# Opening of a graph-attention kernel: x by column halves, a semaphore for the weights, score rows by one transpose, x2 behind chunk 0's adjacency

**Profile.** How to read it: one execution, slowest core, us unless ns; L and a number is a source line. 1 busy time by engine, 2 the same in 40 slices (tenths; PEclk the granted TensorE clock), 3 DMA queues, 4 the chain that set the end, 5 groups by cost and what they waited for, 6 DMA issues and landing times.

```text
span 747.5 us, 16765 instructions
## 1 busy us (share of the span) xinstructions
PE 681.4 (91%) x7040; PEld 552.2 (74%) x7040; DVE 525.4 (70%) x866; ACT 527.9 (71%) x745; POOL 221.9 (30%) x237
## 2 busy tenths in 40 slices
PE   1740899899999999999999999999999999999985
PEld 1610799899899999999999999999984444545542
DVE  1539996999999899899899989989877011111112
ACT  1439999999999998999898999899632233232213
POOL 1309023316535254652851440522412000000000
PEclk9966899999999999999999999999999999999998
DMA  8949999602961960990690200010015103333001
GB/s 199 141 40 96 212 106 180 104 2 109 117 73 54 173 73 15 190 95 2 182 110 7 58 16 2 2 30 2 2 38 216 30 14 141 141 140 135 10 11 28
DMA packets 35549, 61.65 MB, mean 82 GB/s; under 512 B 4500, under 2 KB 26260, under 8 KB 33940
## 3 DMA queue, kind: packets, MB, share of 16 engines
q0 software_dynamic: 18432, 16.79, 24.8%
q1 hardware_dynamic: 17040, 43.79, 19.6%
q10 hardware_dynamic: 8, 0.07, 0.0%
HBM read 94.11 MB, written 16.84 MB: 148 GB/s over the span
## 4 chain that ended last, share of the span: by engine, by line
PE 71%; ACT 18%; SPq 4%; DMA 3%; issue 2%; DVE 1%; DVEq 0%; ACTq 0%
PE ps L578 25%; PE ps L588 23%; ACT ring L688 16%; PE ps L627 15%; PE ps L609 6%; DMA eps_all<-in_L_gnn_eps_dram 2%; PE ps L617 2%; ACT parts L695 1%; DMA s_rows<-parts 1%; SPq L377 1%; SPq L378 1%; SPq L372 1%; SPq L379 1%; SPq L369 0%; ACT parts L715 0%
## 5 line engine op out<-in xcount | busy, mean ns | idle before, releaser
L688 ACT ACTIVATE ring<-s_all,dbig 128x512 fp8e4<-128x512 f32 x590 | 432.0, 860 | 24.4 <-PE ps L578 24.4
L578 PE MATMUL ps<-parts,ring 128*128 128x132 f16 x4096 | 415.3, 222 | 23.3 <-DVE parts L926 20.1
L588 PE MATMUL ps<-parts,maskT 128*128 128x260 f16 x2048 | 393.2, 273 | 0.2 <-issue 0.2
L578 PEld LDWEIGHTS ps<-parts,ring 128*128 128x128 fp8e4 x4096 | 324.6, 97 | 52.1 <-issue 24.7
L985 DVE TENSOR_SCALAR ring<-s_all,dneg 128x512 uint8<-128x512 f32 x434 | 226.1, 613 | 18.6 <-PE ps L578 18.6
L588 PEld LDWEIGHTS ps<-parts,maskT 128*128 128x128 fp8e4 x2048 | 161.4, 97 | 0.4 <-issue 0.4
L964 DVE TENSOR_TENSOR ring<-ring,maskT 128x2048 int32<-128x2048 int32 x64 | 151.3, 2365 | 6.6 <-ACT ring L688 6.6
L1094 DVE TENSOR_TENSOR sums<-ps,xs 128x512 f32<-128x512 f32 x8 | 5.5, 692 | 134.7 <-PE ps L617 134.7
L448 POOL DMA_DIRECT2D mask<-in_adj_dram x128 | 76.6, 620 | 72.8 <-DVE maskT L865 41.5
L627 PE MATMUL ps<-maskT,mask 128*128 128x512 fp8e4 x384 | 89.6, 387 | 0.0
L805 ACT ACTIVATE s_all<-ps,bias 128x512 f32<-128x512 f32 x48 | 33.0, 687 | 62.4 <-PE ps L609 62.4
(11 more groups left out here) (109 smaller groups left out, 349.9 us busy)
## 6 DMA issues: line engine op xcount, KB each, us to landing
mask<-in_adj_dram POOLq DMA_DIRECT2D x128, 128.0 KB, 17.3
mask_words<-maskT SPq DMA_DIRECT2D x6, 2048.0 KB, 7.8
maskT<-mask_words SPq DMA_DIRECT2D x4, 2048.0 KB, 9.1
s_all<-s_rows SPq DMA_DIRECT2D x7, 1024.0 KB, 15.3
ring<-mask_words SPq DMA_DIRECT2D x2, 2048.0 KB, 11.2
xs<-in_x_dram SPq DMA_DIRECT2D x4, 512.0 KB, 8.7
ring<-in_L_gnn_x_dram SPq DMA_DIRECT2D x4, 512.0 KB, 15.0
x_sums<-sums SPq DMA_DIRECT2D x8, 256.0 KB, 10.8
```

What stands on the lines that cost most here:

```text
L578: mm = pe.matmul(ps[:, bank, at:at + HB], ringf8[:, c % RING, h, cols, k], head_parts[:, c * K + k, h], start=(c == 0 and k == 0 and (h == ...
L588: mm = pe.matmul(ps[:, 2 * t + 1, HB:HB + width], maskTf8[:, par, c, cols, k], z_x2_part[:, c * K + k, r, 0:width], start=False, stop=done ...
L688: return act.activation(ringf8[:, c % RING, h, :, k], s_all[:, par, h, :], ACT.Relu, bias=dbig[:, c * K + k, h:h + 1], scale=STEP_GAIN, sa ...
```

**Old kernel.**

- median of 3 runs: 750.4 us (747.76 to 750.54)
- profiled execution, its own time: 749.65 us
- its span: 747.5 us
- PE busy: 681.4 us (91%)
- DVE busy: 525.4 us (70%)
- ACT busy: 527.9 us (71%)
- POOL busy: 221.9 us (30%)
- granted TensorE clock, mean: 0.973

**Task.**

```python
# x, x2: 4096 x 128; adj: 4096 x 4096 of 0 and 1; H = 4 heads of FH = 32
hp = (x @ W).reshape(n, H, FH)
s = einsum('nhf,hf->hn', hp, a[:, :FH]);  d = einsum('nhf,hf->hn', hp, a[:, FH:])
e = leaky_relu(s[:, :, None] + d[:, None, :], 0.2)
attn = softmax(where(adj > 0, e, -inf), axis=2)
x = layernorm(x + elu(einsum('hij,jhf->ihf', attn, hp)))
# then two 3-layer networks over neighbour sums
def conv(v, eps, W, b):
    h = (2 + eps) * (adj @ v)
    for i in range(3): h = relu(h @ W[i].T + b[i])
    return h
out = layernorm(x + concat(conv(x, eps1, W1, b1), conv(x2, eps2, W2, b2)) @ Wm.T + bm)
```

**Modification.** x is loaded in two column halves with a semaphore each, and its transposes and the chunk 0 scores follow by halves. The weights move ahead of x2 on the queue, with a semaphore of their own; bias, bm and eps come later. The scores d and s are kept in two tiles; s of all rows is turned by one PE transpose, copied by DVE, and stored, in place of 8 matmuls of 512 columns (16 in the trace) and two ACT copies. x2 gets another buffer (the one of xT, which the adjacency of chunk 1 overwrites), is loaded when chunk 0's adjacency has landed, and is scaled and split during steps 1 to 3 of chunk 0; its product for the first three steps is made at the end of chunk 0. The adjacency loads of chunk 1 wait for x2's second part. The transposes of chunk 0's mask are spread between other DVE work.

```diff
-X2_FROM = 0
+X2_FROM = 3
-        s_dram = nc.dram_tensor("s_rows", [H, N], F32).ap()
+        s_dram = nc.dram_tensor("s_rows", [NC, H, K, P], F32).ap()
-        x2raw = flat_ring[:, RING * H * CH - NT * F:].rearrange("p (t f) -> p t f", f=F)
+        x2raw = xT.rearrange("p (t f) -> p t f", f=F)
 @block.sync
-            for b in (0, 2, 1, 3):
-                sp.dma_start(xs[b * Q:(b + 1) * Q, :, :]..., x_v[b]).then_inc(x_landed, 16)
+            for half in range(2):
+                for b in (0, 2, 1, 3):
+                    sp.dma_start(xs[b * Q:(b + 1) * Q, half * NT // 2:(half + 1) * NT // 2, :]...,
+                        x_v[b, :, half * NC // 2:(half + 1) * NC // 2]).then_inc(x_landed[half], 16)
+            for l in range(L):
+                sp.dma_start(wraw[:, l, :], w1[l]).then_inc(wt_landed, 16)
+                sp.dma_start(wraw[:, L + l, :], w2[l]).then_inc(wt_landed, 16)
+            sp.dma_start(wraw[:, 2 * L:2 * L + 2, :], ...).then_inc(wt_landed, 16)
...
+            sp.wait_ge(xw_sums, NC)
+            sp.wait_ge(adj_landed[K - 1], 16 * NB)
             for b in (0, 2, 1, 3):
                 sp.dma_start(x2raw[b * Q:(b + 1) * Q, :, :]..., x2_v[b]).then_inc(x2_landed, 16)
-            (the loads of w1, w2, wm, counted on gin_w_landed)
+            sp.wait_ge(s_row_ready, 1)
+            sp.dma_start(s_v, s_rows[:]).then_inc(s_stored, 16)
             (bias, bm, eps1, eps2 as before, on gin_w_landed)
 @block.gpsimd
-            pool.wait_ge(x_landed, 16 * NB)
+            pool.wait_ge(x_landed[0], 16 * NB)
             load_chunk(0)
...
-            pool.wait_ge(s_row_sums, 2)
+            pool.wait_ge(x2_second, 1)
             load_chunk(1)
 @block.tensor
+            turn_x(range(NC // 2))             # behind x_landed[0]
+            (the four matmuls of chunk 0's scores)
+            pe.wait_ge(x_landed[1], 16 * NB)
+            turn_x(range(NC // 2, NC))
...
-            pe.wait_ge(gin_w_landed, 16 * (2 * L + 6))
+            pe.wait_ge(wt_landed, 16 * (2 * L + 1))
             (8 transposes of wraw)
-            for half in range(2):
-                if half == 1:
-                    pe.wait_ge(wt_ready, 1)
-                for g in range(half * 4, half * 4 + 4):
-                    last = pe.matmul(ps[0:H, g, :], wext[:, F + H:F + 2 * H], xT[:, g * CH:(g + 1) * CH], ...)
-                last.then_inc(s_row_sums, 1)
-            pe.wait_ge(s_row_ready, 2)
+            pe.wait_ge(ds_ready, NC)
+            pe.transpose(ps[:, 4, 0:P], s_cols[:], ident[:]).then_inc(s_turned, 1)
+            pe.wait_ge(wt_ready, 1)
+            pe.wait_ge(s_row_ready, 1)
 @block.scalar
-            act.wait_ge(wt_turned, 1)
-            act.activation(wt[:]...).then_inc(wt_ready, 1)      # ahead of compare_first
 def compare_first():
                 (4 compares, then the exponentials vz and uw)
+                act.wait_ge(wt_turned, 1)
+                act.activation(wt[:]...).then_inc(wt_ready, 1)
-                for k, h in steps[4:10]:
+                for k, h in steps[4:6]:
                     greater(0, 0, 0, k, h)
-                (two copies to s_rows, with first_parts(0), first_parts(1) between, then the store)
-                for k, h in steps[10:]:
+                first_parts(0); first_parts(1)
+                for k, h in steps[6:]:
                     last = greater(0, 0, 0, k, h)
                 for c in range(1, NC):
                     if c == 1:
+                        first_parts(2); first_parts(3)
+                    if c == 2:
                         act.wait_ge(x2_scale, 1)
-                        act.wait_ge(s_stored, 16)
                         act.activation(x2part[:, 0], x2raw, ACT.Copy, scale=x2top[:, 2:3]).then_inc(x2_first, 1)
-                    if 2 <= c < 5:
+                    if 3 <= c < 5:
                         first_parts(2 * c - 2); first_parts(2 * c - 1)
 @block.vector
-            dve.wait_ge(x2_landed, 16 * NB)
-            dve.tensor_reduce(x2top[:, 0:1], ...).then_inc(x2_top, 1)     # in the opening
+            turn(0, 0, 0)
+            dve.wait_ge(s_turned, 1)
+            dve.tensor_copy(s_rows[:], ps[:, 4, 0:P]).then_inc(s_row_ready, 1)
             dve.wait_ge(topall_ready, 1)
...
+            turn(0, 0, 1)
 def open_stage():
-                product(0..1), turn(0, 0, 0..3), second_parts(0..1), product(2..3)
+                product(0..1), turn(0, 0, 2), second_parts(0..1), turn(0, 0, 3), product(2..3)
 def feed_first_chunk(c):
                 if c == 1:
-                    (x2's second part)
+                    x2_maximum(); second_parts(2); second_parts(3); x2_scales()
+                if c == 2:
+                    product(4); product(5)
+                if c == 3:
+                    x2_rest()                  # x2's second part
-                if 2 <= c < 5:
+                if 3 <= c < 5:
                     second_parts(2 * c - 2), second_parts(2 * c - 1)
-                if 2 <= c < 4:
-                    product(2 * c), product(2 * c + 1)
+                if c == 3:
+                    product(6); product(7)
```

More of the change, by code:

```diff
@@ L88, in gat_gin_resnorm_kernel @@
         wext = sb("wext", [P, F + 2 * H], F32)
-        ds = sb("ds", [P, NT, 2 * H], F32)
+        d_cols = sb("d_cols", [P, NT, H], F32)
+        s_cols = sb("s_cols", [P, NT * H], F32)
+        s_rows = sb("s_turned_rows", [P, P], F32)
         dneg = sb("dneg", [P, NT, H], F32)
@@ L113, in gat_gin_resnorm_kernel @@
         ps = ctx.enter_context(nc.psum_tensor("ps", [P, 8, 512], F32))
-        flat_ring = ring[:].rearrange("p r h i -> p (r h i)").bitcast(F32)
         group_parts = parts[:, :, :, 0:2 * H * G].rearrange("p t r (q n) -> p t r q n", q=2)
@@ L164, in gat_gin_resnorm_kernel @@
         mask_v = [maskT[:, r].rearrange("p c i -> p (c i)") for r in range(2)]
-        s_v = s_dram.rearrange("h (c i) -> c h i", i=CH)
-        x_landed = sem("x_landed")
+        s_v = s_dram.rearrange("c h k i -> (c h k) i")
+        x_landed = [sem(f"x_landed{half}") for half in range(2)]
         w_landed = sem("w_landed")
+        wt_landed = sem("wt_landed")
         gin_w_landed = sem("gin_w_landed")
@@ L196, in gat_gin_resnorm_kernel @@
         wt_ready = sem("wt_ready")
-        s_row_sums = sem("s_row_sums")
+        s_turned = sem("s_turned")
         s_row_ready = sem("s_row_ready")
@@ L317, in attention_output, with hp_bank @@
                                      rden[:, t0:t1].unsqueeze(3).to_broadcast([P, t1 - t0, H, FH]), ALU.mult)
+        def hp_bank(g):
+            return 2 * ((g + 2) % 4)
         steps = [(k, h) for k in range(K) for h in range(H)]
@@ L341, in _ @@
             sp.dma_start(a_all, a.partition_broadcast(P)).then_inc(w_landed, 16)
-            for b in (0, 2, 1, 3):
-                sp.dma_start(xs[b * Q:(b + 1) * Q, :, :].rearrange("p (c k) f -> p c (k f)", k=K),
-                             x_v[b]).then_inc(x_landed, 16)
+            for half in range(2):
+                for b in (0, 2, 1, 3):
+                    sp.dma_start(xs[b * Q:(b + 1) * Q, half * NT // 2:(half + 1) * NT // 2, :].rearrange(
+                        "p (c k) f -> p c (k f)", k=K),
+                        x_v[b, :, half * NC // 2:(half + 1) * NC // 2]).then_inc(x_landed[half], 16)
+            for l in range(L):
+                sp.dma_start(wraw[:, l, :], w1[l]).then_inc(wt_landed, 16)
+                sp.dma_start(wraw[:, L + l, :], w2[l]).then_inc(wt_landed, 16)
+            sp.dma_start(wraw[:, 2 * L:2 * L + 2, :],
+                         wm.rearrange("o (q i) -> o q i", q=2)).then_inc(wt_landed, 16)
             def load_s(n, par):
-                sp.dma_start(s_all[:, par, :, :], s_v[n].partition_broadcast(P)).then_inc(s_landed[par], 16)
+                sp.dma_start(s_all[:, par, :, :], s_dram[n].rearrange("h k i -> h (k i)").partition_broadcast(P)
+                             ).then_inc(s_landed[par], 16)
             def store_x2_sums(n):
@@ L498, in _, with turn_x @@
         def _(pe):
-            pe.wait_ge(ident_ready, 1)
-            pe.wait_ge(x_landed, 16 * NB)
-            for g in range(NC):
[L503 to L518, removed]
+            def turn_x(groups):
+                for g in groups:
+                    if g >= NC // 2:
+                        if g % 2 == 0:
+                            pe.wait_ge(xt_even, g // 2 - 1)
+                        else:
+                            pe.wait_ge(xt_odd, g // 2 - 1)
+                    for k in range(K):
+                        last = pe.transpose(ps[:, g % (NC // 2), k * P:(k + 1) * P], xs[:, g * K + k, :], ident[:])
+                    last.then_inc(xt_turned, 1)
+            pe.wait_ge(ident_ready, 1)
+            pe.wait_ge(x_landed[0], 16 * NB)
+            turn_x(range(NC // 2))
+            pe.wait_ge(w_src_ready, 1)
+            pe.wait_ge(xt_even, 1)
+            for h in range(H):
+                last = pe.matmul(ps[:, 4 + h, :], w_src_all[:, h, :], xT[:, 0:CH], start=True, stop=True)
```

(150 more changed lines are left out.)

13 lines of the change are left out of this document (4 added, 9 removed).

**Outcome.** Change in run time: -1.6%.

| | before | after |
|---|---|---|
| median | 750.47 us (747.76 to 751.78, 4 runs) | 737.54 us (737.14 to 740.29, 4 runs) |
| span of the profiled execution | 747.5 us | 735.3 us |
| granted TensorE clock, mean | 0.973 | 0.972 |
| first attention matmul on PE | 77.29 us | 49.45 us |
| first matmul of chunk 1 on PE | 141.30 us | 127.40 us |

The ratio is 0.984, with a 95% interval of 0.9804 to 0.9876. The change makes the kernel faster by 1.6%.

A forecast was written before the change was run, and what follows sets the result against it. The prediction took TensorE to bound almost the whole kernel. PE starts about 28 us earlier but ends chunk 0 near 127 us instead of 141, so 750.4 - 14 = 736 us, between 726 and 745.

The forecast's parts named there:

- 28 us of earlier start: Before chunk 0's attention: small loads leave the wait, row matmuls and copies go, so PE starts about 28 us earlier.
- 14 us given back in chunk 0: Within chunk 0: x2 work between compares makes PE wait, so PE ends chunk 0 near 127 us instead of 141.
- TensorE is the limit, so its start carries to the end: Whole kernel: TensorE bounds almost all of it, so an earlier attention start that compares can feed moves the end equally.
- The start at 49 us: Opening: first compares, exponentials and two operand copies finished near 46 us, mask near 49, PE starting about 28 us earlier.
- Work on half of x: Opening, chunk 0 scores: ready near 29 us instead of 34.5; no separate size given for the halves.
- x2 behind the adjacency: Chunk 0, steps 1 to 4: x2 lands near 45 to 48 us; PE waits about 8 us before step 3.
- x2's products left out and added at the end as cancelling: Chunk 0: x2 products omitted from the first three steps and added at its end cancel, changing nothing in the sum.
- The way to no gain: Chunk 1's adjacency waits for x2's split, lands 35 us later, ring runs dry: about 753 us; chance of slower 0.03.

**Why the forecast came out, and what it did not see.**

The forecast was 736 us between 726 and 745 us, and the kernel took 737.54 us. The sum was 28 us of earlier start, less 14 us given back in chunk 0. The main cause of the gain is one wait that ended too late: with a semaphore of their own for the weights, and nothing else changed, the kernel went from 751.83 to 741.01 us. Point by point:

- **TensorE is the limit, so its start carries to the end.** This held in the main. It is busy 100.00 of 100.00 us from 400 to 500 us in both kernels. But the forecast carried all 14 us on, and of 13.90 us of lead at the first matmul of chunk 1, 10.75 us are left at the last evacuation of the attention stage. PE waited 2.69 us within chunk 1 for a masked block, and its granted clock was 0.52 just after. DVE's part in it: it first waited 7.0 us in three pieces for the last sums of chunk 0, to which x2's products were now added, and then its seven compares took 6.39 us while POOL combined these sums; before, the seven ahead of the same block took 2.89 us. Seven compares of 7.22 us beside POOL were there before too, one block later (at 144.85 us), and PE did not wait for them. The loss goes with x2's move: from chunk 1's first matmul to the last evacuation it took 416.29 us before, 419.44 us after, 419.43 us in both other kernels that kept x2 behind the adjacency, and 415.93 us with x2 put back. Which part of the move does it was not tried alone.
- **The start at 49 us.** Forecast 28 us earlier, measured 27.84 (77.29 to 49.45 us). (The forecast put 5.45 us beside the score-row copies and their store; that is the store alone, the two copies took 1.84 and 1.85 us more. Its sum does not use them.) The largest part is one false dependency. PE needed the network weights, but waited on a semaphore that bias and eps counted too, and the last eps landed at 47.2 us; ACT stood idle 15.7 us behind it. With nothing but a semaphore for the weights added to the kernel before, the start came 11.47 us earlier and the time fell from 751.83 to 741.01 us. This is the main cause of the outcome: 10.8 us by itself, against 12.9 to 14.3 us for the whole change. (At the last evacuation the traces show 8.12 of 10.75 us.) The Trainium skill, DMA: Bandwidth & Descriptors, Rules for kernel authors, says to dedicate a semaphore to a DMA. Here seven loads still share one, and what counted was that it left out the loads that PE did not need.
- **Work on half of x.** Making PE and POOL wait for both halves moved the start from 49.45 to 54.66 us and gave 744.11 us. So the halves are worth about 5 us of start.
- **x2 behind the adjacency.** The forecast said that its maximum, split and copies would sit between the compares of steps 1 to 4, that PE would wait about 8 us before step 3 and a few more around it, and that chunk 0 would end 14 us earlier than before. PE waited 7.89 us before step 3, 4.61 before step 1 and 0.58 before step 2, and chunk 1 began 13.90 us earlier. The last masked block of chunk 0 was ready at 111.2 us (forecast 113). From mask to mask ahead of step 3 DVE had 13.8 us of work (4.48 for the split, two operand halves, two products, compares, mask) where a step of PE is 5.8 to 7.4 us. With the maximum and the split cut to one tile in 32, PE waited 6.81 us in all in place of 13.08. So DVE's x2 work makes about half of the waits.
- **What the 14 us were made of.** The forecast had waits alone, and x2's products left out and added at the end as cancelling. Net of the 2.40 us that PE waited in this chunk before, the waits give back 10.68 us. Added at the end, the products took 4 times 1.34 us, and a step without them took 5.86 us instead of 7.40, three times: by these numbers, as an estimate, 0.7 us too much, so they nearly cancel. About 2.5 us more went with TensorE's clock, which the forecast had no term for: granted 0.50 from 49.45 to 52.40, from 61.28 to 66.00 and from 83.67 to 86.60 us, where the kernel before had one such stretch, 77.29 to 82.00 us.
- **What the forecast did not ask.** It took the cost inside chunk 0 as the price of the early start. The run that put x2 back, and kept all else, started 10.42 us later (59.87 us) and yet took 731.67 us against 737.57 us. Placed ahead of step 0, the x2 work overlaps compares that ACT must make anyway, and afterwards the ring is filled ahead of PE: chunk 0 took 64.37 us, with no wait in it but one of 2.38 us at its end. Placed between the steps, the same work empties the ring. The gain of the change is that of its other parts, less some 6 us for this one.
- **How close it came.** That 736 us came within 1.6 us is in part luck. The lead at the end of the attention was 10.75 us, not 14, and 1.5 us of the rest lie in the last layers, which the change does not touch (7.32 us before, 5.81 us after).
- **The way to no gain** that the forecast named was chunk 1's adjacency, issued behind x2's split, with DVE's transposes late for it and about 753 us. It was issued from 74.51 us on, against 57.52 before, but DVE's transposes of chunk 1 never waited for it; its first stood at 85.82 us straight behind the work ahead of it.

The replacement of sixteen row matmuls and two ACT copies by one transpose was not tried alone. The kernel with x2 put back differs from the one with the weights' semaphore alone by the halves, the transpose, the weights ahead of x2 on the queue and the order of DVE's transposes, and the time went from 741.01 to 731.67 us. The start moved by 5.95 us, hardly more than the halves give. A further 3.1 us lie behind chunk 1's first matmul (419.04 against 415.93 us to the last evacuation); the kernel with the semaphore alone had a clock of 0.50 there after its wait of 2.69 us. How much belongs to the transpose stays open.

**What to carry to other kernels.**

Look for a semaphore that counts more than its waiter needs: the last and smallest transfer on the queue then sets the start. An early start of the bounding engine is worth only what its feeders can keep up; measure the lead again where the steady state begins. Where work must be done once, try it ahead of the first step, where another engine's fill time can hide it, before putting it between steps whose feeders have no slack; here that was worth 5.9 us.

**What the runs showed of the hardware.**

The last layers took different times in kernels that do not differ there. Their twelve matmuls in the chain took 5.81 us in both traces of the changed kernel and in the one with x2 put back, 7.32 us in the kernel before and in the one with x2's work cut short, and 8.59 and 8.63 us in those with the weights' semaphore alone and with all of x waited for. The granted clock just there was 1.00 in the kernel after and 0.89 in the kernel before, over the stretches below, against 1.00 for most of the run; PE is idle between these layers for part of the time. What sets it was not tried.

```profile
715.00:729.50 14.50, 8.94 (x38) 4.58 (x37) 4.86 (x20) 5.57 (x9) 0.00 (x0) 1.00 0.07 18
```

```profile
726.00:742.00 16.00, 10.20 (x36) 4.97 (x34) 5.11 (x23) 5.57 (x9) 0.00 (x0) 0.89 0.07 16
```

That is up to 2.8 us between traces in a part that no edit touches, so for small changes the lead is better read at a fixed matmul than from the span.

After three of the four waits up to step 3 of chunk 0 the clock was low: 0.50 of full speed, which is the lower level of 1.2 GHz. Ahead of these stretches PE had been idle for 20.55, 4.61 and 7.89 us. After the idle time of 0.58 us, at 69.92 us, it was 1.00.

```profile
49.00:52.40 3.40, 2.96 (x28) 2.99 (x29) 3.40 (x2) 3.40 (x6) 0.00 (x0) 0.50 1.01 251
...
61.28:66.00 4.72, 4.72 (x44) 4.72 (x45) 4.71 (x9) 4.72 (x8) 0.00 (x0) 0.50 0.01 3
...
83.67:86.60 2.93, 2.93 (x22) 2.54 (x23) 2.93 (x3) 2.93 (x6) 2.93 (x6) 0.50 1.09 97
```

Some DVE instructions took longer beside POOL's. Seven compares took 6.39 us beside POOL's combine and 2.89 us elsewhere. A 128x128 instruction that took 0.23 us in the kernel after took 1.96 us beside the memset below, and ended at 34.69 us, just after it.

```profile
31.04 3.58 POOL L468 MEMSET parts<- 128x4096 f16 x1
```

The Trainium skill, SBUF — State Buffer, Who interferes with whom, says that when a DVE instruction in a two-port mode and a GpSimd one meet, the one issued first has a shared port pair for its whole length and the other blocks. The 1.96 us agree with that; whether these instructions ran in such a mode is not shown by a trace.
